# First layer's scan: the order of the y sum and the turned product on TensorE

## The chip, the cores and the metric

The kernel runs on one core of one Trainium2 chip. The metric is the device time of one execution in microseconds (us). The engines are TensorE (PE, its weight loads PEld), VectorE (DVE), ScalarE (ACT), GpSimd (POOL) and SyncE (SP, which issues the DMAs).

## The reference, cut to what matters

Four layers follow one another; the change lies in the first. It holds a selective scan over 4 images, 2 branches each, in four directions over the 4096 pixels, with 16 states for each of 128 channels:

```python
def step(h, inp):
    u_t, d_t, B_t, C_t = inp
    dA = jnp.exp(d_t[..., None] * A)
    h = dA * h + (d_t * u_t)[..., None] * B_t[:, :, None, :]
    return (h, jnp.einsum('bkdn,bkn->bkd', h, C_t))
_, ys = lax.scan(step, h0, (uT, dT, BT, CT))
```

So for each state: a decay (an exponential), a product of `delta * u` with that state's B, the scan, a product with that state's C, and the sum of these products over the 16 states, which is y.

## The kernel before, in words

`scan_stage` (lines 646 to 1035) runs once for each image and branch, 8 times. Channels lie on the 128 partitions. The 4 x 4096 pixels are cut in G = 16 groups of T = 1024, and a group has N = 16 steps, one for each state, so S = 256 steps s; below a step is named by n = s % 16. Four groups make one direction; between them the states are carried on.

The order of the work is written out by hand, engine by engine, and semaphores tie the engines together. For a step:

- ScalarE computes the decay (`decay`, line 885). For most steps it goes to PSUM (`da_ps[s % 2]`); for the steps in `ON_TURN` (1, 3, 5, 8, 10, 12, 14) to SBUF (`da_sb`, in the profile `s_gate`).
- The product with B is made in one of three ways. Steps 6 and 15 (`ON_POOL`): GpSimd (line 1024). Steps in `ON_TURN`, the turned ones: ScalarE multiplies a transposed copy of `delta * u` (`times_b_t`, line 907), and TensorE turns the result back into `da_ps[s % 2]` by 8 transposes of 128 x 128 (`turn_back`, line 790). The other steps: TensorE spreads a row of B over the partitions (`spread_b`, line 772, bf16) and VectorE multiplies (line 965).
- VectorE runs the scan (line 1006).
- ScalarE keeps the last column (`carry_on`, line 891), GpSimd multiplies the states with C (`times_c`, line 1032, into one of 4 `prod` buffers) and TensorE adds the product to y in PSUM by a multiplication with the identity (`sum_y`, line 830: two matmuls of 512 columns, which the profile records as 4).

Once for each group, for the next one: `delta_rows` on TensorE (line 765) and its copy on ScalarE (line 857), abs, exp and ln on ScalarE, a sum on VectorE (line 955), `delta * u` on GpSimd (line 1016), and `turn_du` on TensorE (line 779, 8 transposes) with its copy on ScalarE (line 897). `delta_rows`, `spread_b` and `turn_du` write the same two PSUM banks `b_ps`, so each waits (`b_ps_free`) until the one before it has been read; the list `turns` fixes their order. `turn_du` stands behind the `spread_b` of step 13 and so waits for VectorE's product of step 13; it is taken at n = 12. `delta_rows` stands behind the `spread_b` of the next group's step 0; it is taken at n = 0.

TensorE's own loop, which the change touches: at step s it takes the turns that are due, then `turn_back(s + 1)` if s + 1 is a turned step, then `sum_y(s - 4)` (LAG is 4; the sum of n = 0 is done together with that of n = 1). What they wait for:

- `turn_back(s + 1)`: ScalarE's products for it, and the scan of step s - 1, which reads the same PSUM tile.
- `sum_y(s - 4)`: the product of step s - 4 (`prod_done`), and for n = 0 that y of the group before has been read.
- A scan: its decay and its product, and for its `hs` buffer the product and the carry of four steps before.
- GpSimd's `times_c(s)`: the scan, the loaded row of C, and `y_done` of step s - 4.

GpSimd does its second multiplication of a group for a later step 15 right behind `times_c` of step 9 (line 1024), and that for step 6 behind step 0. After the last group VectorE adds y to its place (`keep_y`, line 977), and that ends the stage.

Of the kernel before, what the change touches and what calls it, by code (L numbers as in the profile page):

```python
# [187 lines left out]
def layer0(nc, A, x_in, x_out):  # L188
# [20 lines left out]
    with ExitStack() as ctx:  # L209
# [441 lines left out]
        def scan_stage():  # L651
# [11 lines left out]
            S = G * N  # L663
# [17 lines left out]
            def on_turn(s):  # L681
                return s % N in ON_TURN
# [14 lines left out]
            def turns_between(lo, hi):  # L697
                return [n for n, turn in enumerate(turns) if lo < turn[0] <= hi]

            def half_of(half):  # L700
                return slice(half * BANK, (half + 1) * BANK)
# [4 lines left out]
            def src(g, lo=0, n=T):  # L706
                k, at = pieces[g]
                return (u if k % 2 == 0 else ut)[:, at + lo:at + lo + n]
# [7 lines left out]
            def dbu_t_of(s):  # L716
                return dbu_t[:, (turn_until[s] - 1) % 2, :, :]
# [13 lines left out]
            with nc.Block() as block:  # L731
                @block.sync
                def _(sp):
                    def load_b(s):
                        at = pool_until[s] - 1
                        if at >= POOL_BUFS:
                            sp.wait_ge(st["scan_done"], pool_steps[at - POOL_BUFS] + 1)
                        sp.dma_start(dbu_of(s), row_of(s // N, s % N)).then_inc(b_loaded[at % POOL_BUFS], 16)

                    def load_split(g):  # L740
                        if g >= 2:
                            sp.wait_ge(st["b_ready"], ON_DVE * (g - 1))
                        for part in range(3):
                            sp.dma_start(split[part * 2 * N:(part + 1) * 2 * N, g % 2, :], bc_rows_of(g, part))\
                              .then_inc(split_loaded[g % 2], 16)

                    load_split(0)
                    for s in range(FETCH):
                        if on_pool(s):
                            load_b(s)  # L750
                    for s in range(S):
                        g, n = s // N, s % N
                        if s + FETCH < S and on_pool(s + FETCH):
                            load_b(s + FETCH)
                        if s >= C_BUFS:
                            sp.wait_ge(st["prod_done"], s - C_BUFS + 1)
                        sp.dma_start(cs[:, s % C_BUFS, :], row_of(g, N + n)).then_inc(c_loaded[s % C_BUFS], 16)
                        if n == 0 and g + 1 < G:
                            load_split(g + 1)

                @block.tensor
                def _(pe):
                    def delta_rows(g):
                        for j in range(2):
                            last = pe.matmul(b_ps[:, j, :], dt_comb[:, pieces[g][0], :], src(g, j * BANK, BANK),
                                             start=True, stop=True)
                        last.then_inc(st["v_ready"], 1)

                    def spread_b(s):
                        g, n = s // N, s % N  # L770
                        for j in range(2):
                            last = pe.matmul(b_ps[:, j, :], select[:, n, :], split[0:6 * N, g % 2, half_of(j)],  # L772
                                             start=True, stop=True)
                        last.then_inc(st["b_ready"], 1)

                    def turn_du(g):
                        pe.wait_ge(st["du_done"], g + 1)
                        for j in range(T // C):
                            last = pe.matmul(b_ps[:, j // 4, j % 4 * C:(j % 4 + 1) * C],
                                             du[:, g % 2, j * C:(j + 1) * C], ident[:, :],  # L780
                                             start=True, stop=True, is_transpose=True)
                        last.then_inc(st["du_turned"], 1)

                    def turn_back(s):

                        pe.wait_ge(st["dbu_t_done"], 2 * turn_until[s])
                        if s >= 2:
                            pe.wait_ge(st["scan_done"], s - 1)
                        for j in range(T // C):
                            last = pe.matmul(da_ps[s % 2][:, j // 4, j % 4 * C:(j % 4 + 1) * C],  # L790
                                             dbu_t_of(s)[:, j, :], ident[:, :],
                                             start=True, stop=True, is_transpose=True)
                        last.then_inc(st["dbu_back"], 1)

                    def b_ps_free(at):

                        if at == 0:
                            pe.wait_ge(st["delta_done"], 1)
                            return
                        key, what, n = turns[at - 1]  # L800
                        if what == "v":
                            pe.wait_ge(st["v_copied"], n + 1)
                        elif what == "l":
                            pe.wait_ge(st["delta_done"], n + 1)
                        elif what == "t":
                            pe.wait_ge(st["du_t_kept"], n + 1)
                        else:
                            pe.wait_ge(st["dbu_done"], dve_until[n])

                    def take(at):  # L810
                        key, what, n = turns[at]
                        if what == "l":
                            return
                        b_ps_free(at)
                        if what == "v":
                            delta_rows(n)
                        elif what == "t":
                            turn_du(n)
                        else:
                            if n % N == 0:  # L820
                                pe.wait_ge(split_loaded[n // N % 2], 48 * (n // N // 2 + 1))
                            spread_b(n)

                    def sum_y(s):
                        g, n = s // N, s % N
                        pe.wait_ge(st["prod_done"], s + 1)
                        if n == 0 and g >= 1:
                            pe.wait_ge(st["y_kept"], g)
                        for j in range(2):
                            last = pe.matmul(y_ps[:, j, :], ident[:, :], prod[:, s % PROD_BUFS, half_of(j)],  # L830
                                             start=(n == 0), stop=(n == N - 1))
                        last.then_inc(st["y_done"], 1)

                    delta_rows(0)
                    for at in turns_between(-N, 1):
                        take(at)
                    for s in range(S + LAG):
                        for at in turns_between(s + 1, s + 2):
                            take(at)
                        if s + 1 < S and on_turn(s + 1):  # L840
                            turn_back(s + 1)
                        n = (s - LAG) % N
                        if s >= LAG and n == 1:
                            sum_y(s - LAG - 1)
                        if s >= LAG and n != 0:
                            sum_y(s - LAG)

                @block.scalar
                def _(act):
# [305 lines left out]
        with nc.Fori(0, B) as b:  # L1155
            image_stage(b)
            with nc.Fori(0, 2) as br:
                branch_stage(br)
                scan_stage()
                output_stage()  # L1160
            finish_stage(b)
# [1401 lines left out]
```

## Time and profile before

| what | before |
|---|---|
| time, median of 3 runs | 11584.64 us (11584.51 to 11590.65) |
| the profiled execution: its own time | 11583.17 us |
| the profiled execution: its span | 11581.5 us |
| scan stages: first scan to last scan | 196.1 us to 7554.9 us, 8 stages |
| busy over the span: PE, DVE, ACT, POOL | 84%, 74%, 59%, 61% |
| mean granted TensorE clock over the span | 0.93 of full speed |

The profiled execution lies 1.5 us below the median. Shares over the span mix four layers; the rows further down are therefore cut to the scan stages. Busy times are us; "idle before" is the time in which the engine had nothing to run, with what ended it. A wait for several semaphores is put down to the one that came last. Rows of a timeline merge equal instructions that follow one another (x8 is eight records), so the start of one row to the start of the next is what the first took of the queue, where there is no idle time between.

### The profile page before, as it was taken

Reading aid. Unit: us, or ns where it says so; the run is one execution under the profiler, and the core shown is the slowest. Engines: PE = TensorE matmul, PEld = TensorE weight load, DVE = VectorE, ACT = ScalarE, POOL = GpSimd, SP = SyncE. Lnnn points to the kernel's source line nnn. Section 1 sums busy time; section 2 is a strip of 40 time slices with the busy share of each in tenths; the row PEclk is TensorE's granted clock in tenths of the full one; section 3 lists DMA queues with packets and bytes.
Section 4 is the critical chain, followed back from the end, with each engine's and each line's share of the span. In section 5 each row is a group of like instructions: output and inputs, shape, how many; then the busy total and the mean of one; then the engine's idle time right before and its main releaser. Section 6 shows DMA issues by size and latency. Waiting matters only on the chain. (4 is left out here: it accounts for less than half of the span.)

```text
span 11581.5 us, 133015 instructions
## 1 busy us (share of the span) xinstructions
PE 9707.3 (84%) x42216; PEld 5035.9 (43%) x42216; DVE 8560.1 (74%) x6674; ACT 6777.0 (59%) x14133; POOL 7091.4 (61%) x3796
## 2 busy tenths in 40 slices
PE   7887887888888688788778878879898898969997
PEld 3443443344344244344334434424333333329997
DVE  5996997799699599699869969967576666761112
ACT  4885884787688488588568868857343333330000
POOL 2994993698599199499559949935455554630000
PEclk8998998999899799899889989989898989989998
DMA  3663663565465366466445546620323232320001
GB/s 113 208 205 137 205 203 125 176 206 182 158 208 195 104 204 205 137 204 206 140 159 204 201 141 208 204 76 26 93 76 104 80 100 81 99 90 2 2 2 59
DMA packets 501075, 1599.25 MB, mean 138 GB/s; under 512 B 70928, under 2 KB 108784, under 8 KB 498936
## 3 DMA queue, kind: packets, MB, share of 16 engines
q1 hardware_dynamic: 445016, 1438.72, 36.7%
q0 software_dynamic: 55296, 151.07, 4.4%
q8 instruction: 392, 6.42, 0.2%
q14 instruction: 371, 3.04, 0.1%
HBM read 1475.00 MB, written 114.31 MB: 137 GB/s over the span
## 5 line engine op out<-in xcount | busy, mean ns | idle before, releaser
L1032 POOL TENSOR_TENSOR s_prod<-s_hs,s_cs 128x1024 f32<-128x1024 f32 x2048 | 4782.1, 2368 | 1223.4 <-DVE s_hs L1006 863.3
L830 PE MATMUL p_banks<-s_prod,s_ident 128*128 128x512 f32 x8192 | 3773.8, 599 | 0.0
L907 ACT ACTIVATE s_gate<-s_gate,s_b_cols 128x128 f32<-128x128 f32 x7168 | 2263.2, 387 | 0.3
L830 PEld LDWEIGHTS p_banks<-s_prod,s_ident 128*128 128x128 f32 x8192 | 1510.9, 193 | 1459.9 <-issue 1400.1
L1956 POOL DMA_INDIRECT s_corners<-corner_table,s_index x1152 | 1177.6, 1022 | 951.2 <-POOLq L52 451.3
L1006 DVE TENSOR_TENSOR_SCAN s_hs<-s_gate,s_carry,p_banks 128x1024 f32<-128x1024 f32 x672 | 1571.3, 2338 | 88.3 <-ACT s_gate L885 88.3
L1006 DVE TENSOR_TENSOR_SCAN s_hs<-p_banks,s_carry,s_dbu 128x1024 f32<-128x1024 f32 x672 | 1567.9, 2333 | 8.7
L885 ACT ACTIVATE p_banks<-s_work,s_a_neg 128x1024 f32<-128x1024 f32 x1152 | 1268.5, 1101 | 233.0 <-DVE s_hs L1006 221.8
L790 PE MATMUL p_banks<-s_ident,s_gate 128*128 128x128 f32 x7168 | 963.9, 278 | 478.5 <-DVE s_hs L1006 476.9
L885 ACT ACTIVATE s_gate<-s_work,s_a_neg 128x1024 f32<-128x1024 f32 x896 | 1025.3, 1144 | 381.8 <-DVE s_hs L1006 373.7
L790 PEld LDWEIGHTS p_banks<-s_ident,s_gate 128*128 128x128 f32 x7168 | 816.7, 143 | 924.6 <-ACT s_gate L907 493.2
L2217 ACT ACTIVATE s_probs<-p_banks 128x1024 f32<-128x1024 f32 x512 | 524.8, 1025 | 1072.3 <-PE p_banks L2110 1066.2
L965 DVE TENSOR_TENSOR s_dbu<-s_work,p_banks 128x1024 f32<-128x1024 f32 x896 | 1072.9, 1197 | 34.2 <-PE p_banks L772 34.2
L1991 DVE TENSOR_REDUCE s_row_max<-p_banks 128x2 f32<-128x1024 f32 x512 | 621.9, 1222 | 360.3 <-PE p_banks L2097 351.5
L772 PE MATMUL p_banks<-s_split,s_select 96*128 96x512 bf16 x1792 | 556.2, 392 | 277.9 <-DVE s_dbu L965 143.2
L2097 PE MATMUL p_banks<-s_k,s_q 32*128 32x512 f32 x2048 | 615.2, 726 | 115.3 <-DVE s_row_max L1991 80.6
L1024 POOL TENSOR_TENSOR s_dbu_pool<-s_dbu_pool,s_work 128x1024 f32<-128x1024 f32 x256 | 607.5, 2373 | 0.0
L2104 PE MATMUL p_banks<-s_q,s_k 32*128 32x512 f32 x2048 | 584.1, 646 | 6.5 <-ACT s_probs L2217 4.0
L2129 PE MATMUL p_banks<-s_probs,s_v_t 128*64 128x512 f32 x2048 | 554.2, 619 | 0.4
L2363 PE MATMUL p_banks<-s_turned,s_taps 128*128 x4536 | 519.1, 277 | 41.1 <-issue 22.2
L1006 DVE TENSOR_TENSOR_SCAN s_hs<-s_gate,p_banks 128x1024 f32<-128x1024 f32 x224 | 510.0, 2277 | 52.6 <-ACT s_gate L885 52.6
L2363 PE MATMUL p_banks<-s_lines,s_taps 128*128 x4536 | 520.9, 278 | 27.5 <-issue 21.1
(272 smaller groups left out, 12033.4 us busy)
## 6 DMA issues: line engine op xcount, KB each, us to landing
s_cs<-bc_rows SPq DMA_DIRECT2D x2048, 512.0 KB, 4.3
s_dbu_pool<-bc_rows SPq DMA_DIRECT2D x256, 512.0 KB
s_split<-bc_parts SPq DMA_DIRECT2D x384, 64.0 KB, 4.8
s_x<-x_after_layer SPq DMA_DIRECT2D x48, 512.0 KB, 6.1
s_corners<-corner_table,s_index POOLq DMA_INDIRECT x1152
corner_table<-s_corners SPq DMA_DIRECT2D x8, 2178.0 KB
s_u<-x SPq DMA_DIRECT2D x32, 512.0 KB, 6.1
gate_kept<-s_gate SPq DMA_DIRECT2D x32, 512.0 KB, 2.6
```

The costliest lines, as they stand in the source:

```text
L790: last = pe.matmul(da_ps[s % 2][:, j // 4, j % 4 * C:(j % 4 + 1) * C], dbu_t_of(s)[:, j, :], ident[:, :], start=True, stop=True, is_transp ...
L830: last = pe.matmul(y_ps[:, j, :], ident[:, :], prod[:, s % PROD_BUFS, half_of(j)], start=(n == 0), stop=(n == N - 1))
L885: act.activation(decay_of(s), delta[:, g % 2, :], ACT.Exp, scale=a_neg[:, k * N + n:k * N + n + 1]).then_inc(st["da_done"], 1)
L907: last = act.activation(dbu_t_of(s)[:, j, :], du_t[:, j, :], ACT.Identity, scale=b_col(s, j))
L965: dve.tensor_tensor(dbu_of(s), du[:, g % 2, :], flat(b_ps), ALU.mult)\
L1006: dve.tensor_tensor_scan(ordered(hs[:, s % STATES, :], g), ordered(decay_of(s), g), ordered(dbu_of(s), g), 0.0 if first else carry[:, n:n ...
L1024: pool.tensor_tensor(dbu_of(s), dbu_of(s), du[:, g % 2, :], ALU.mult)\
L1032: pool.tensor_tensor(prod[:, s % PROD_BUFS, :], hs[:, s % STATES, :], cs[:, s % C_BUFS, :], ALU.mult)\
L1956: pool.indirect_dma_start(out=corners[:, t % CORNER_BUFS, k, :], out_offset=None, in_=table[:, :], in_offset=bass.IndirectOffsetOnAxis(ap= ...
L1991: dve.tensor_reduce(row_max[:, t, j:j + 2], banks[:, row_pair(p):row_pair(p) + 2, :], AX_X, ALU.max).then_inc(st["reduced"], 1)
L2097: last = pe.matmul(banks[:, row_pair(p) + n, :], q4[on, t * C:(t + 1) * C], k4[on, piece(j + n)], start=True, stop=True)
L2363: last = pe.matmul(banks[:, n % 4, 0:HALF * W], taps[:, n_taps, tap, :], buf[:, bass.ds(before, 1), half * HALF:(half + 1) * HALF, tap:tap ...
```

## The change

In TensorE's loop `turn_back(s + 1)` moves behind the sums of the same step. Nothing else is touched; the orders of the other engines and of the DMA queues are word for word the same.

```diff
--- before.py
+++ after.py
@@ -837,13 +837,13 @@
                     for s in range(S + LAG):
                         for at in turns_between(s + 1, s + 2):
                             take(at)
-                        if s + 1 < S and on_turn(s + 1):
-                            turn_back(s + 1)
                         n = (s - LAG) % N
                         if s >= LAG and n == 1:
                             sum_y(s - LAG - 1)
                         if s >= LAG and n != 0:
                             sum_y(s - LAG)
+                        if s + 1 < S and on_turn(s + 1):
+                            turn_back(s + 1)
 
                 @block.scalar
                 def _(act):
```

TensorE from the transposes of step 12 (L790, the first row) to the `spread_b` of step 2 (L772, the last row). L830 are the sums (x2 for one step), L779 is `turn_du`, L765 `delta_rows`. Before:

```order
L790 MATMUL p_banks<-s_ident,s_gate 128x128 x8
L830 MATMUL p_banks<-s_prod,s_ident 128x512 x2
L779 MATMUL p_banks<-s_ident,s_work 128x128 x8
L830 MATMUL p_banks<-s_prod,s_ident 128x512 x2
L790 MATMUL p_banks<-s_ident,s_gate 128x128 x8
L830 MATMUL p_banks<-s_prod,s_ident 128x512 x2
L772 MATMUL p_banks<-s_split,s_select 128x512 x2
L830 MATMUL p_banks<-s_prod,s_ident 128x512 x4
L765 MATMUL p_banks<-s_u,s_dt_comb 128x512 x2
L790 MATMUL p_banks<-s_ident,s_gate 128x128 x8
L830 MATMUL p_banks<-s_prod,s_ident 128x512 x2
L772 MATMUL p_banks<-s_split,s_select 128x512 x2
```

And with the change, the same stretch:

```order
L790 MATMUL p_banks<-s_ident,s_gate 128x128 x8
L779 MATMUL p_banks<-s_ident,s_work 128x128 x8
L830 MATMUL p_banks<-s_prod,s_ident 128x512 x4
L790 MATMUL p_banks<-s_ident,s_gate 128x128 x8
L772 MATMUL p_banks<-s_split,s_select 128x512 x2
L830 MATMUL p_banks<-s_prod,s_ident 128x512 x4
L765 MATMUL p_banks<-s_u,s_dt_comb 128x512 x2
L830 MATMUL p_banks<-s_prod,s_ident 128x512 x2
L790 MATMUL p_banks<-s_ident,s_gate 128x128 x8
L772 MATMUL p_banks<-s_split,s_select 128x512 x2
```

The sum of step 7 has gone ahead of the transposes of step 12, that of step 9 ahead of those of step 14, and that of step 12 ahead of those of the next group's step 1.

The end of a stage on TensorE, from the transposes of step 12 of the last group on. Before:

```order
L790 MATMUL p_banks<-s_ident,s_gate 128x128 x8
L830 MATMUL p_banks<-s_prod,s_ident 128x512 x4
L790 MATMUL p_banks<-s_ident,s_gate 128x128 x8
L830 MATMUL p_banks<-s_prod,s_ident 128x512 x14
```

And with the change:

```order
L830 MATMUL p_banks<-s_prod,s_ident 128x512 x2
L790 MATMUL p_banks<-s_ident,s_gate 128x128 x8
L830 MATMUL p_banks<-s_prod,s_ident 128x512 x4
L790 MATMUL p_banks<-s_ident,s_gate 128x128 x8
L830 MATMUL p_banks<-s_prod,s_ident 128x512 x12
```

Behind the last transposes (step 14) stand six sums where seven stood.

## Rows read from the trace of the kernel before

**Rows 1.** Windows: stretch, length, busy PE, PEld, DVE, ACT, POOL; PEclk, DMA, GB/s

```profile
244.00:906.00 662.00, 579.34 (x2054) 290.25 (x2053) 646.78 (x352) 561.69 (x1306) 622.12 (x269) 0.98 0.61 206
```

**Rows 2.** Waits, whole execution: waiter, releaser, total us, times, longest

```profile
PE p_banks L790 <- DVE s_hs L1006: 476.9, 494, 3.1
...
POOL s_prod L1032 <- PE p_banks L830: 353.3, 218, 4.1
...
DVE s_hs L1006 <- ACT s_gate L885: 140.9, 120, 3.7
```

**Rows 3.** Timeline, VectorE, one group: start, us, operation, [idle before, releaser]

```profile
672.23 2.35 DVE L1006 TENSOR_TENSOR_SCAN s_hs<-s_gate,s_carry,p_banks 128x1024 f32<-128x1024 f32 x1 [0.92 <-ACT s_gate L885]
...
705.05 1.20 DVE L965 TENSOR_TENSOR s_dbu<-s_work,p_banks 128x1024 f32<-128x1024 f32 x1
706.16 2.35 DVE L1006 TENSOR_TENSOR_SCAN s_hs<-s_gate,s_carry,p_banks 128x1024 f32<-128x1024 f32 x1
...
710.65 2.33 DVE L1006 TENSOR_TENSOR_SCAN s_hs<-s_gate,s_carry,p_banks 128x1024 f32<-128x1024 f32 x1
712.89 1.21 DVE L965 TENSOR_TENSOR s_dbu<-s_work,p_banks 128x1024 f32<-128x1024 f32 x1
...
719.51 2.35 DVE L1006 TENSOR_TENSOR_SCAN s_hs<-s_gate,s_carry,p_banks 128x1024 f32<-128x1024 f32 x1 [0.92 <-ACT s_gate L885]
```

**Rows 4.** Timeline, TensorE, the same group

```profile
703.04 1.06 PE L790 MATMUL p_banks<-s_ident,s_gate 128*128 128x128 f32 x8 [0.68 <-DVE s_hs L1006]
703.94 1.88 PE L830 MATMUL p_banks<-s_prod,s_ident 128*128 128x512 f32 x4
706.30 1.09 PE L779 MATMUL p_banks<-s_ident,s_work 128*128 128x128 f32 x8 [0.48 <-DVE s_dbu L965]
707.23 1.88 PE L830 MATMUL p_banks<-s_prod,s_ident 128*128 128x512 f32 x4
708.95 1.04 PE L790 MATMUL p_banks<-s_ident,s_gate 128*128 128x128 f32 x8
709.82 1.88 PE L830 MATMUL p_banks<-s_prod,s_ident 128*128 128x512 f32 x4
711.54 0.60 PE L772 MATMUL p_banks<-s_split,s_select 96*128 96x512 bf16 x2
711.98 3.60 PE L830 MATMUL p_banks<-s_prod,s_ident 128*128 128x512 f32 x8
715.41 1.88 PE L765 MATMUL p_banks<-s_ut,s_dt_comb 128*128 128x512 f32 x4
717.13 1.04 PE L790 MATMUL p_banks<-s_ident,s_gate 128*128 128x128 f32 x8
718.00 1.88 PE L830 MATMUL p_banks<-s_prod,s_ident 128*128 128x512 f32 x4
```

**Rows 5.** Timeline, ScalarE, the same group

```profile
717.33 1.12 ACT L857 ACTIVATE s_work<-p_banks,s_dt_b 128x1024 f32<-128x1024 f32 x1 [1.77 <-PE p_banks L765]
718.35 1.13 ACT L885 ACTIVATE s_gate<-s_work,s_a_neg 128x1024 f32<-128x1024 f32 x1
```

**Rows 6.** Timeline, GpSimd, the same group

```profile
702.70 2.38 POOL L1024 TENSOR_TENSOR s_dbu_pool<-s_dbu_pool,s_work 128x1024 f32<-128x1024 f32 x1
```

**Rows 7.** Timeline, end of the last scan stage

```profile
7550.63 1.07 PE L790 MATMUL p_banks<-s_ident,s_gate 128*128 128x128 f32 x8 [1.11 <-DVE s_hs L1006]
7551.54 12.18 PE L830 MATMUL p_banks<-s_prod,s_ident 128*128 128x512 f32 x28
...
7547.01 13.93 POOL L1032 TENSOR_TENSOR s_prod<-s_hs,s_cs 128x1024 f32<-128x1024 f32 x6
...
7563.76 1.22 DVE L977 TENSOR_TENSOR s_pad_t<-s_pad_t,p_banks 128x1024 f32<-128x1024 f32 x1 [6.55 <-PE p_banks L830]
```

**Rows 8.** Windows, the group behind

```profile
727.60:731.00 3.40, 1.41 (x9) 0.86 (x8) 3.40 (x3) 3.40 (x8) 3.40 (x2) 1.00 0.54 198
731.00:734.40 3.40, 3.26 (x5) 1.47 (x6) 3.40 (x3) 1.64 (x4) 0.70 (x1) 0.50 0.66 230
```

## Prediction

> **What bounds the scan now.** I read four things in this order: the busy shares over one scan stage, the table of waits over the whole execution, the timeline of one group of 16 steps engine by engine, and the end of the last scan stage. In the stretch that holds the groups of a stage without its start and its last group, VectorE works 646.8 of 662.0 us [rows 1]: it is the bound, and only its gaps can be won. The table of waits [rows 2] gives them: 140.9 us in 120 waits, which are 15 in each of 8 stages. The longest is 3.7 us, the start of a stage. If there is one such in each stage, 112 waits are left with (140.9 - 8 x 3.7) / 112 = 1.0 us each, one to a group; in the group shown it is the 0.92 us before the scan of step 1 at 719.51 [rows 3]. TensorE's 476.9 us before the transposes of `turn_back` and GpSimd's 353.3 us behind TensorE [rows 2] are longer, but neither engine is the bound, so they are worth only what VectorE gets of them.
>
> Why does step 1 wait? Read it backwards. Its scan waits for its decay on ScalarE, at 718.35, which stands in the queue behind the copy at 717.33 of the next group's delta rows, and that behind `delta_rows` on TensorE, 715.41 to 717.29 [rows 4, 5]. TensorE has no pause from 706.30 on [rows 4]: its run starts with `turn_du`, which waits for VectorE's product of step 13 (705.05 plus 1.20) [rows 3]. So a group has two halves: VectorE without a gap from step 1 to the product of step 13, then a run of TensorE from there to step 1 of the next group.
>
> **The change part by part.** No work is added or taken away; on TensorE `sum_y(s - 4)` now stands ahead of `turn_back(s + 1)`. VectorE, ScalarE, GpSimd and the DMA queues keep their order, so no DMA is moved. One sum takes 1.72 us of the queue (709.82 to 711.54), one `turn_back` 0.87 (708.95 to 709.82) [rows 4]; both are read from start to start.
>
> *Steps 3, 8, 10 and 12: nothing.* The idle time before these transposes takes up the sum or a part of it. Step 12 shows it: the transposes wait 0.68 us for a scan and start at 703.04, and the sum behind them is done by 705.66, with TensorE idle until 706.30 [rows 4]. Step 5 has no sum ahead of it (n is 0 there). What hides these moves is the time of one scan and mostly one product on VectorE (2.24 and 1.11 us) between the scan that frees the PSUM tile and the one that needs it, against 1.72 plus 0.87 plus a drain of 0.17. With that cover gone, a step would cost what step 14 does. Step 3 is the tightest that keeps it.
>
> *Step 14: a new wait.* In front of its transposes stand `turn_du` and the sum of step 8, and TensorE comes to them at 708.95, when the wait for the scan of step 12 is already over. There is no gap that the sum of step 9 could fill: its product has been there since 702.70 [rows 6], but it cannot overtake `turn_du`, and that cannot start before 706.25. So the transposes start at 708.95 + 1.72 = 710.67 and end 1.04 later, at 711.71; with 0.04 us to the reader (ScalarE starts 717.33 after an end at 717.29) the scan of step 14, now at 710.65 with no product ahead of it, starts at 711.75: **1.10 us late**.
>
> *Step 1: another wait in place of the old one.* Up to the start of `delta_rows` TensorE does the same work as before, so 715.41 stays, and the copy and the decay stay. VectorE's product of step 16, which `delta_rows` needs, moves from 712.89 to about 714.0 and ends at 715.2, still in time. But now the sum of step 12 stands ahead of the transposes of step 1: they start at 717.13 + 1.72 = 718.85, end at 719.89, and the scan starts at 719.93 instead of 719.51. So the two waits, 1.10 less what is left of it by then, replace one of 0.92, and the group ends **0.42 us later**. What is queued behind the late scan is all of VectorE's next group; `carry_on`, the next decays and GpSimd's products wait for it in turn. GpSimd's product behind the sum of step 12 comes earlier, which is worth nothing.
>
> This pair is there for 14 groups of a stage (those followed by a group with `delta_rows`): 14 x 0.42 = 5.9 us. The 15th has the wait of step 14, with no `delta_rows` behind it to hide it in: 1.1 us. The 16th has neither, as it has no `turn_du`.
>
> *The end of a stage: a gain.* The last `turn_back` at 7550.63 waits for a scan, then seven sums run without a pause from 7551.54 for 12.18 us, and VectorE waits 6.55 us for the last [rows 7]. In the new order the sum of step 9 is done before the transposes: six sums, one less, 1.72 us. GpSimd's last product ends at 7560.9 and the last sum then needs 1.9 us, to 7562.8 at the latest, 1.0 us before the present end; if GpSimd's run moves up too, the full 1.7 comes. I take 1.7.
>
> Sum without the clock: 8 x (5.9 + 1.1 - 1.7) = 8 x 5.3 = **+42 us**.
>
> *TensorE's clock.* In the group behind the one shown the granted clock is 1.00 over 727.60 to 731.00, where TensorE works 1.41 of 3.40 us, mostly the transposes of step 5 between two pauses, and then 0.50 over the next 3.4 us [rows 8]: 1.2 instead of 2.4 GHz. Over the 662 us the mean is 0.98 [rows 1], so some 26 us at the lower level, 7 such stretches in 14 groups. They cost VectorE nothing now, as they fall where the sums have room. The change makes a second thin stretch: the sum of step 7 moves ahead of the transposes of step 12, and from 702.85 to 706.30 TensorE has 0.87 us of transposes and nothing else. What follows is exactly the run in which nothing is spare. If the clock falls there, 2.8 to 3.4 us of that run go at half speed, 1.4 to 1.7 us lost, all of it on the path. How often it does, the trace before cannot show: never gives 0, as often as now gives 7 x 1.5 x 8 = 84 us. I take 2 to a stage, since a loss of 1.5 us moves the next group's stretch: 8 x 2 x 1.5 = 24 us.
>
> The profiled execution took 11583.2 us; 11583.2 + 42 + 24 = **11649 us**. The median of the runs shown, 11584.6, stands 1.5 us above it, which I leave in the range.
>
> **Rivals.**
> 1. *The sums fill the pauses, and the wait of step 1 goes (faster).* If TensorE reached the sum of step 9 before the scan of step 12 ends, it would do it in a pause and come to `delta_rows` 1.3 us earlier. Then 0.92 x 14 x 8 = 103 us and the 14 us of the stages' ends go: 11466 us. The 476.9 us of pauses speak for it. Against it: there is no pause before the transposes of step 14 in [rows 4], because `turn_du` binds the run. It decides if that run starts at least 1.0 us earlier than at 706.30, or if the late scan of step 14 is not late.
> The Trainium skill speaks for this rival: Perfetto Trace Analysis, section Matmul Optimizations, wants matmuls executed back-to-back in batches, and its section Optimization Strategies wants the matmul engine kept as highly utilized as possible. By that rule the sum would be the one of this rival, since the pauses before the transposes shrink; by the rows it is TensorE's order within its one long run that counts, and I go by the rows.
> 2. *The two waits cancel (no change).* If the transposes of step 1 are seen by the scan as early as their queue time (719.72), or ScalarE's decay comes later for another reason, a group loses 0.2 us or nothing; with nothing the sum is 8 x (1.1 - 1.7) = -5 us, 11578 us.
> 3. *The clock falls in most groups (much slower).* 42 + 84 gives 11709 us. For it: the new thin stretch is no busier than the one behind which it falls now. Against it: each loss shifts the groups.
>
> **How the numbers follow.** Forecast 0.65, rival 1 0.06, rival 2 0.12, rival 3 0.17. About 0.2%, 23 us, is what a measurement of this kernel can tell from no change. The forecast has 42 us without any fall of the clock and 42 + 48 with four in each stage; with 0.1 us either way on a group's 0.42 (11 us in all) this is 11614 to 11684, and the range reaches to 11608 and, into rival 3, to 11692. Faster 0.06, same 0.12, slower 0.82 follow from the cases.
>
> **What the profile after would show.** Right: VectorE has two waits in a group, about 1.0 us before the scan of step 14 and 0.3 before that of step 1, both ended by TensorE's transposes instead of ScalarE; the time from one step 1 to the next is 47.7 us where it was 47.28 [rows 3]; the last wait of a stage is 4.9 us, not 6.55; a few groups are 1.5 us longer, each with the clock at 0.50 behind `turn_du`. Wrong: if step 14 starts without a wait, the main term is gone; if other turned steps wait as well (3, 8, 10, 12), the cover that I gave them was too generous, and the time is above the range.

## The result

| | median | runs from to | ratio to before | 95% interval |
|---|---|---|---|---|
| before | 11585.33 us | 11584.51 to 11590.65 | | |
| changed | 11680.2 us | 11676.36 to 11681.61 | 1.0081 | 1.0063 to 1.0099 |

The change makes the kernel 95 us slower. One execution of the changed kernel, at a mean granted clock of 0.763, took 12850.71 us; it is left out of the row and of the ratio. The profiled execution took 11681.61 us with a span of 11680.0 us, 98.5 us over the span before.

### The profile page after: what moved, and what is told of

The parts are those of the page before. It is cut to its first block and busy times, and to the rows that moved or that the text cites. A ratio compares the mean times of both kernels' runs of the same rounds, so it can differ in the third digit from the quotient of the medians.

```text
span 11680.0 us, 133015 instructions
## 1 busy us (share of the span) xinstructions
PE 9777.2 (84%) x42216; PEld 5075.1 (43%) x42216; DVE 8572.9 (73%) x6674; ACT 6791.9 (58%) x14133; POOL 7097.8 (61%) x3796
## 5 line engine op out<-in xcount | busy, mean ns | idle before, releaser
L830 PE MATMUL p_banks<-s_prod,s_ident 128*128 128x512 f32 x8192 | 3848.1, 603 | 0.1
L830 PEld LDWEIGHTS p_banks<-s_prod,s_ident 128*128 128x128 f32 x8192 | 1546.8, 194 | 1486.0 <-issue 1326.9
L790 PEld LDWEIGHTS p_banks<-s_ident,s_gate 128*128 128x128 f32 x7168 | 822.0, 143 | 747.1 <-issue 736.1
L790 PE MATMUL p_banks<-s_ident,s_gate 128*128 128x128 f32 x7168 | 962.0, 278 | 156.6 <-DVE s_hs L1006 151.3
L772 PE MATMUL p_banks<-s_split,s_select 96*128 96x512 bf16 x1792 | 552.0, 390 | 426.2 <-DVE s_dbu L965 290.7
```

## The profile after

The table of waits over the whole execution (waiter, releaser, total us, times, longest), the same lines as [rows 2]:

```profile
PE p_banks L772 <- DVE s_dbu L965: 290.7, 306, 3.9
...
PE p_banks L779 <- DVE s_dbu L965: 261.3, 120, 2.2
...
PE p_banks L790 <- DVE s_hs L1006: 151.3, 144, 3.1
...
DVE s_hs L1006 <- issue: 102.2, 178, 2.9
```

TensorE now idles 151.3 us ahead of the transposes where it idled 476.9 [rows 2]. The pauses are not filled, though: they have moved. The two waits for VectorE's product above them, ahead of the `spread_b` (L772) and of `turn_du` (L779), were much shorter before:

```profile
PE p_banks L772 <- DVE s_dbu L965: 143.2, 128, 3.9
...
PE p_banks L779 <- DVE s_dbu L965: 55.5, 120, 0.5
```

The three together were 675.6 us and are 703.3. And VectorE's scans wait more often. The list of what ended the idle time of the scans (us, times):

```profile
  issue: 102.2, 178
  ACT p_banks L885: 42.3, 15
  PE p_banks L790: 39.5, 34
  ACT s_gate L885: 29.2, 8
  POOL s_prod L1032: 14.3, 5
```

These add up to 227.5 us; before, all of it was one row, 140.9 us [rows 2]. "issue" stands where the profile shows no releaser at the wait's end. What the waits of steps 14 and 1 wait for is read from the times: each of these scans, but for step 1 of a stage's first group, starts 0.09 to 0.10 us behind the end of its transposes, while its decay has been there for 0.49 us or more. The group that answers to [rows 3], on VectorE (start, us, operation, [idle before]); its step 1 starts at 679.57:

```profile
679.57 2.35 DVE L1006 TENSOR_TENSOR_SCAN s_hs<-s_gate,s_carry,p_banks 128x1024 f32<-128x1024 f32 x1 [0.22 <-issue]
...
715.76 2.33 DVE L1006 TENSOR_TENSOR_SCAN s_hs<-p_banks,s_carry,s_dbu 128x1024 f32<-128x1024 f32 x1
719.14 2.35 DVE L1006 TENSOR_TENSOR_SCAN s_hs<-s_gate,s_carry,p_banks 128x1024 f32<-128x1024 f32 x1 [1.05 <-issue]
...
727.32 2.35 DVE L1006 TENSOR_TENSOR_SCAN s_hs<-s_gate,s_carry,p_banks 128x1024 f32<-128x1024 f32 x1 [0.22 <-issue]
```

Two waits where there was one: 1.05 us before step 14 (719.14) and 0.22 before the next step 1 (727.32). The group is 727.32 - 679.57 = 47.75 us long, before 47.28. TensorE in the same group, as [rows 4]:

```profile
710.38 1.06 PE L790 MATMUL p_banks<-s_ident,s_gate 128*128 128x128 f32 x8
713.64 1.09 PE L779 MATMUL p_banks<-s_ident,s_work 128*128 128x128 f32 x8 [2.20 <-DVE s_dbu L965]
...
718.01 1.04 PE L790 MATMUL p_banks<-s_ident,s_gate 128*128 128x128 f32 x8
...
722.75 1.89 PE L765 MATMUL p_banks<-s_ut,s_dt_comb 128*128 128x512 f32 x4
724.48 1.88 PE L830 MATMUL p_banks<-s_prod,s_ident 128*128 128x512 f32 x4
726.19 1.04 PE L790 MATMUL p_banks<-s_ident,s_gate 128*128 128x128 f32 x8
```

The run from `turn_du` (713.64) is what it was, in another order: from its start to the start of `delta_rows` 9.11 us, in [rows 4] 715.41 - 706.30 = 9.11 too. The transposes of step 14 start at 718.01 and end at 719.05, 0.09 us before the scan; those of step 1 start at 726.19 behind the sum of step 12. Ahead of `turn_du` TensorE has a pause of 2.20 us, where [rows 4] have 0.48.

In three groups of nearly every stage the wait of step 14 is longer. One of them, on TensorE and VectorE, and the windows ahead of it and over it (columns as in [rows 1]):

```profile
423.24 1.06 PE L790 MATMUL p_banks<-s_ident,s_gate 128*128 128x128 f32 x8
426.45 1.97 PE L779 MATMUL p_banks<-s_ident,s_work 128*128 128x128 f32 x8 [2.14 <-DVE s_dbu L965]
428.21 4.36 PE L830 MATMUL p_banks<-s_prod,s_ident 128*128 128x512 f32 x8
432.41 1.04 PE L790 MATMUL p_banks<-s_ident,s_gate 128*128 128x128 f32 x8
...
433.54 2.29 DVE L1006 TENSOR_TENSOR_SCAN s_hs<-s_gate,p_banks 128x1024 f32<-128x1024 f32 x1 [2.77 <-ACT p_banks L885]
...
422.70:426.00 3.30, 1.61 (x10) 0.85 (x8) 3.30 (x3) 2.87 (x7) 3.30 (x3) 1.00 0.69 248
426.00:429.40 3.40, 2.95 (x10) 2.43 (x11) 3.40 (x3) 1.62 (x4) 3.40 (x2) 0.55 0.15 55
```

From 422.7 to 426.0 TensorE has 1.61 us of work at a granted clock of 1.00; then the clock is 0.55 over the next 3.4 us, `turn_du` and a part of the two sums run at 1.2 GHz, the transposes of step 14 end at 433.45, and its scan waits 2.77 us.

The end of the last stage, as [rows 7]:

```profile
7644.20 1.06 PE L790 MATMUL p_banks<-s_ident,s_gate 128*128 128x128 f32 x8 [1.11 <-DVE s_hs L1006]
7645.10 10.74 PE L830 MATMUL p_banks<-s_prod,s_ident 128*128 128x512 f32 x24
...
7655.88 1.22 DVE L977 TENSOR_TENSOR s_pad_t<-s_pad_t,p_banks 128x1024 f32<-128x1024 f32 x1 [5.11 <-PE p_banks L830]
```

Six sums (24 records, 10.74 us) stand where seven stood (28 records, 12.18 us), and VectorE waits 5.11 us instead of 6.55.

Below, a "fall" is a stretch in which the granted clock drops to 0.50, 1.2 GHz. From VectorE's timeline I counted, for all 8 stages of this kernel and of those further down (each is described with its experiment), the time from the start of the first scan to that of the last, the waits before the scans of steps 14 and 1 (without the 3.65 us at a stage's start) and the time from the last scan's start to the last addition to y. Per stage, in us ("over 1.5" is counted over all 8 stages):

| kernel | first to last scan | waits, step 14 | waits, step 1 | end |
|---|---|---|---|---|
| before | 750.2 | none | 14 x 1.00 | 8.9 |
| changed | 762.7 | 15, sum 21.0; 23 over 1.5 us in all | 14 x 0.27 | 7.4 |
| keep12 | 762.6 | 16, sum 20.8; 29 over 1.5 us in all | 14 x 0.27 | 8.0 |
| only12 | 750.1 | none | 14 x 1.00 | 8.9 |
| keep14 | 761.0 | 2 or 3, sum 2.8 | 14 x 1.55 | 9.6 |
| keep1 | 761.4 | 15, sum 25.0; 43 over 1.5 us in all | none | 7.4 |
| filler | 759.1 | 15 x 1.08, none over 1.5 | 14 x 0.27 | 7.4 |
| keep1_filler | 753.1 | 15 x 1.08 | none | 7.4 |
| ahead | 735.2 | none | none | 7.4 |
| ahead_only | 746.1 | none | 14 x 0.68 | 8.9 |
| only14 | 752.8 | 15 x 1.08 | none | 8.4 |
| only1 | 756.7 | none | 14 x 1.46 | 8.9 |

So the changed kernel's 98.5 us are 8 x 12.5 = 100 in the groups, 8 x 1.5 = 12 off at the stages' ends, and some 10 us outside the scan stages, which the edit does not touch. That rest is 5509 us before and 5519 here, and lies between 5503 and 5521 us in the traces of the kernels of the table; its cause was not looked for.

## The experiments

All are orders of the same instructions on TensorE, except the two with added matmuls. `EARLY` lists the turned steps whose transposes stay ahead of the sum; all other turned steps are as changed. Against the kernel before:

```diff
+                        turned = s + 1 < S and on_turn(s + 1)
                         for at in turns_between(s + 1, s + 2):
                             take(at)
-                        if s + 1 < S and on_turn(s + 1):
+                        if turned and (s + 1) % N in EARLY:
                             turn_back(s + 1)
                         n = (s - LAG) % N
...
                             sum_y(s - LAG)
+                        if turned and (s + 1) % N not in EARLY:
+                            turn_back(s + 1)
```

**keep12.**

```diff
+                    EARLY = (12,)
```

> The changed kernel, but for step 12 the transposes stay ahead of the sum of step 7, as before; all other turned steps as changed. Theory (TensorE's one long run sets the group's end, and the clock falls into that run only because TensorE is nearly idle ahead of it since the sum of step 7 moved): the waits of steps 14 and 1 stay at 1.05 and 0.2 to 0.3 us, the three waits of 2.8 us in each stage go, 8 x (5.9 + 1.1 - 1.5) = 44 us over before, near 11629 us. Rival (each turned step whose transposes come later costs its share): one of seven steps taken back leaves six sevenths of 95 us, near 11667 us.

Measured: 11680.69 us, ratio 1.0086 (1.0069 to 1.0103). Both expectations miss, the theory's by 52 us. The ordinary waits are as forecast, but the long ones have not gone: 29 in the 8 stages. One of them, on TensorE and VectorE, with the window of the low clock:

```profile
422.68 1.94 PE L790 MATMUL p_banks<-s_ident,s_gate 128*128 128x128 f32 x8 [1.68 <-DVE s_hs L1010]
424.41 2.68 PE L830 MATMUL p_banks<-s_prod,s_ident 128*128 128x512 f32 x4
...
432.36 2.29 DVE L1010 TENSOR_TENSOR_SCAN s_hs<-s_gate,p_banks 128x1024 f32<-128x1024 f32 x1 [2.16 <-ACT p_banks L889]
...
422.60:426.00 3.40, 3.32 (x10) 2.44 (x11) 3.40 (x3) 3.40 (x8) 3.40 (x3) 0.50 0.54 192
```

With the sum of step 7 back behind them, the transposes of step 12 (422.68) now have the pause ahead of them, 1.68 us, as the sum of step 5 still stands ahead of the transposes of step 10 and that of step 6 is done earlier; the clock falls there, and again `turn_du` and its run are behind it. Taking one step back moved the pause by a few us and left it ahead of the run. This kernel does not separate the clock from the order; the fillers further down do.

**only12.**

```diff
+                    EARLY = (1, 3, 5, 8, 10, 14)
```

> The kernel before, with only step 12's transposes moved behind the sum of step 7. Theory: no wait of VectorE is made by the order itself, but the thin stretch of TensorE ahead of the turned product of delta times u is there; where the clock falls behind it the run comes 1.5 to 1.75 us late, 2 or 3 times in a stage: 24 to 42 us over before, 11609 to 11627 us, with long waits before the scan of step 14 or step 1 in those groups alone. If the clock never falls there, 11585 us. Rival (each turned step costs its share): 14 us over before, as a small wait before the scan of step 12 in every group.

Measured: 11585.43 us, ratio 1.000 (0.999 to 1.001): the theory's case in which the clock never falls there. Neither its 24 to 42 us nor the small wait of the rival came. On TensorE, the stretch ahead of `turn_du` and, in an earlier group, the place where the clock does fall:

```profile
703.97 1.09 PE L779 MATMUL p_banks<-s_ident,s_work 128*128 128x128 f32 x8 [1.35 <-DVE s_dbu L969]
...
493.19 1.01 PE L772 MATMUL p_banks<-s_split,s_select 96*128 96x512 bf16 x2 [1.09 <-DVE s_work L959]
```

There is a pause of 1.35 us ahead of `turn_du` (703.97) and no wait over 1.2 us behind it in any group. The clock falls ahead of the product rows of step 7 as before (493.19: 1.01 us for two matmuls that take 0.60 at full clock), where VectorE loses nothing. So step 12 alone costs nothing. The sum of step 7 does not fit in the 0.68 us of idle time that [rows 4] have ahead of these transposes; it pushes them back by some 1.0 us, and the pause behind them is 1.35 us where the changed kernel has 2.20.

**keep14.**

```diff
+                    EARLY = (14,)
```

> The changed kernel, but for step 14 the transposes stay ahead of the sum of step 9. Theory (the end of TensorE's run decides, and the wait of step 14 is time that step 1 would have lost anyway): no wait before step 14 except where the clock falls, 1.3 us before step 1 in 14 groups, the group as long as with the change; 1.1 us less for the 15th group and 1.5 us more at the stage's end: 11680 to 11685 us. Rival (the new wait of step 14 is the loss): 15 x 1.1 x 8 = 132 us less than the change, at or below the time before.

Measured: 11676.58 us, ratio 1.0083 (1.0066 to 1.0100). The rival is out: step 14 waits in 2 or 3 groups of a stage only, and the kernel is as slow as the changed one. The time is lost at step 1, on VectorE:

```profile
729.70 2.35 DVE L1010 TENSOR_TENSOR_SCAN s_hs<-s_gate,s_carry,p_banks 128x1024 f32<-128x1024 f32 x1 [1.38 <-ACT s_gate L889]
```

1.38 us in an ordinary group. The row names ScalarE, but the transposes of step 1 end 0.09 us before this scan starts and the decay 0.49 us before. What ends a group is the end of TensorE's run. The falls have not gone either: in 21 groups of the 8 stages the clock falls in the run, and these are the ones in which step 14 waits.

**keep1.**

```diff
+                    EARLY = (1,)
```

> The changed kernel, but for step 1 the transposes stay ahead of the sum of step 12. Theory: the wait of step 14 stays at 1.05 us, and the scan of step 1 then follows with a wait near 0: a group is 0.1 us longer than before instead of 0.4. 8 x (14 x 0.14 + 1.1 - 1.5) = 13 us and the falls of the clock, 2 or 3 in a stage at 1.75 us, 28 to 42 us: 11625 to 11640 us. Rival (the new wait of step 14 is the loss, step 1 has no part in it): as slow as the change, 11680 us.

Measured: 11655.98 us, ratio 1.0062 (1.0045 to 1.0079), between the two expectations. Step 1 waits for nothing, as the theory has it, and an ordinary wait of step 14 is 1.05 us; but the long ones are 43 where I had put 2 or 3 to a stage. An ordinary group's wait and a long one on VectorE:

```profile
482.20 2.35 DVE L1010 TENSOR_TENSOR_SCAN s_hs<-s_gate,s_carry,p_banks 128x1024 f32<-128x1024 f32 x1 [1.05 <-issue]
...
578.48 2.35 DVE L1010 TENSOR_TENSOR_SCAN s_hs<-s_gate,s_carry,p_banks 128x1024 f32<-128x1024 f32 x1 [2.62 <-ACT p_banks L889]
```

The ordinary waits hold and the number of falls does not: both expectations miss the time.

**filler.** Two matmuls with a matrix of zeros go into TensorE's pause, in 15 of a stage's 16 groups; they add nothing to y.

```diff
+                        if s % N == 12 and s // N + 1 < G:
+                            for j in range(2):
+                                pe.matmul(y_ps[:, j, :], zeros[:, :], u[:, half_of(j)], start=False, stop=False)
                         for at in turns_between(s + 1, s + 2):
                             take(at)
```

> The changed kernel with two more matmuls of 512 columns (with a matrix of zeros, added to y) in TensorE's pause ahead of the turned product of delta times u, in 15 groups of a stage: 1.72 us of work in a pause of 2.2 us, which delays nothing. Theory (the clock falls into the run because of that pause): the 23 waits of 2.8 us before step 14 shrink to 1.05, all groups have the length 47.1 to 47.8 of those without a fall, 23 x 1.75 = 40 us less than the change: 11635 to 11645 us. Rival (the clock falls at that place whatever is done ahead of it): as many long waits, 11680 us.

Measured: 11653.64 us, ratio 1.0057 (1.0040 to 1.0073), some 9 us above the theory's range and 27 below its rival. The group of the long wait above, on TensorE and VectorE:

```profile
422.95 1.88 PE L842 MATMUL p_banks<-s_u,s_zeros 128*128 128x512 f32 x4
425.25 1.09 PE L781 MATMUL p_banks<-s_ident,s_work 128*128 128x128 f32 x8 [0.42 <-DVE s_dbu L970]
...
430.75 2.29 DVE L1011 TENSOR_TENSOR_SCAN s_hs<-s_gate,p_banks 128x1024 f32<-128x1024 f32 x1 [1.17 <-issue]
```

The pause is filled (422.95), `turn_du` takes 1.09 us instead of 1.97, and step 14 waits 1.17. No wait of step 14 is over 1.2 us in any stage. It is 27 us faster than the changed kernel by adding work, which shows the clock's part; that it is not 40 has one visible reason, a new wait of 1.5 us before step 3 of the last group, in 6 of 8 stages:

```profile
917.93 0.61 PE L774 MATMUL p_banks<-s_split,s_select 96*128 96x512 bf16 x2 [2.29 <-DVE s_dbu L970]
918.37 3.56 PE L832 MATMUL p_banks<-s_prod,s_ident 128*128 128x512 f32 x4
921.73 1.10 PE L792 MATMUL p_banks<-s_ident,s_gate 128*128 128x128 f32 x8
...
922.92 2.35 DVE L1011 TENSOR_TENSOR_SCAN s_hs<-s_gate,s_carry,p_banks 128x1024 f32<-128x1024 f32 x1 [1.49 <-issue]
```

The clock falls behind a pause of 2.29 us there (0.50 from 918.4 to 921.8), and the sum of step 14 (3.56 us for four records) stands ahead of the transposes of step 3, which leaves them late. That is the step that the prediction called the tightest. It makes up for some 9 of the missing 13 us.

**keep1_filler.** The same two matmuls in keep1.

> The same two matmuls in the kernel that keeps step 1's transposes ahead of the sum of step 12. Theory: its 43 long waits before step 14 shrink to 1.05 us each, 68 us less: 11585 + 13 = 11598 us, at most 11605. Rival (falls come back elsewhere in the run until the groups have their mean length of 47.8 us again): near 11655 us.

Measured: 11598.85 us, ratio 1.0014 (1.0004 to 1.0023), as the theory has it and 57 us less than keep1. The rival is out: without the pause the falls do not come back into the run. Taking step 1 back is worth 55 us between the two kernels with fillers (11653.64 to 11598.85), and only 24 us between the two without (11680.2 to 11655.98), where more falls took the rest.

**only14 and only1.**

```diff
+                    EARLY = (1, 3, 5, 8, 10, 12)
```

> The kernel before, with only step 14's transposes moved behind the sum of step 9. Theory: step 14 waits 1.05 us (1.14 with what the next instruction no longer overlaps) in 15 groups, step 1 then waits for nothing, a group is 0.1 to 0.15 us longer, and the end of a stage is 1.5 us shorter: 8 x (2.0 + 1.1 - 1.5) = 13 us over before, near 11599 us. TensorE is not idle for long ahead of its run here, since the other sums stay behind their transposes, so no fall of the clock delays it. Rival (falls of the clock come into the run by themselves as soon as a group is longer): 11620 us or more, with waits of 2.8 us.

Measured: 11599.81 us, ratio 1.0011 (1.0002 to 1.0021). The waits are 15 of 1.08 us and none at step 1, and none is long.

```diff
+                    EARLY = (3, 5, 8, 10, 12, 14)
```

> The kernel before, with only step 1's transposes moved behind the sum of step 12. Theory: these transposes end TensorE's run 0.4 us later than ScalarE's decay is there, so the wait before step 1 is 1.3 us instead of 0.9 in 14 groups, nothing else changes: 8 x 5.9 = 47 us over before, near 11632 us. Rival (the copy of the delta rows sets step 1's start, and the transposes have room): 11585 us.

Measured: 11640.54 us, ratio 1.0046 (1.0029 to 1.0063). The wait before step 1 is 1.38 us in an ordinary group, 1.46 in the mean, where it was 1.00; the stage is 6.5 us longer. The theories had 11599 and 11632 us. Each by itself, with a pause of only some 0.5 us ahead of the run, costs what its waits say.

**ahead.** As changed, but step 1's transposes stay ahead (`EARLY = (1,)`), and the sum of step 8 goes ahead of `turn_du`:

```diff
+                        sum_first = s % N == 12 and s < S
+                        if sum_first:
+                            sum_y(s - LAG)
                         for at in turns_between(s + 1, s + 2):
                             take(at)
...
-                        if s >= LAG and n != 0:
+                        if s >= LAG and n != 0 and not sum_first:
                             sum_y(s - LAG)
```

> As the change, but step 1's transposes stay ahead of the sum of step 12, and the sum of step 8 goes ahead of the turned product of delta times u, into the pause. Theory (the length of TensorE's run from that product to the delta rows sets the wait of a group): the run is shorter by one sum of 1.72 us, so step 14's transposes are in time behind the sum of step 9, the delta rows start as soon as VectorE's product of the next step 0 allows, and step 1 waits for nothing: 14 x 1.08 = 15 us less in a stage and 1.5 at its end, 8 x 16.6 = 133 us less than before, 11452 us, to 11480 with falls of the clock. Rival (it is the late transposes of the turned steps that cost, wherever they are): slower than before.

Measured: 11447.55 us, ratio 0.9881 (0.9864 to 0.9897): 138 us less than before, where the theory had 133 and the rival a slower kernel. TensorE's run and VectorE behind it:

```profile
693.16 1.88 PE L830 MATMUL p_banks<-s_prod,s_ident 128*128 128x512 f32 x4
695.52 1.09 PE L779 MATMUL p_banks<-s_ident,s_work 128*128 128x128 f32 x8 [0.48 <-DVE s_dbu L972]
...
703.37 1.99 PE L765 MATMUL p_banks<-s_ut,s_dt_comb 128*128 128x512 f32 x4 [0.29 <-DVE s_dbu L972]
...
705.49 2.33 DVE L1013 TENSOR_TENSOR_SCAN s_hs<-p_banks,s_carry,s_dbu 128x1024 f32<-128x1024 f32 x1
707.73 2.33 DVE L1013 TENSOR_TENSOR_SCAN s_hs<-s_gate,s_carry,p_banks 128x1024 f32<-128x1024 f32 x1
```

The sum of step 8 (693.16) is done before `turn_du` could start (695.52). The run to `delta_rows` is one sum shorter, and at 703.37 TensorE even waits 0.29 us for VectorE. The scan of step 1 (707.73) follows the one before it without a pause. In no group of a stage is there a wait left before a scan, except the 3.65 us at the start.

**ahead_only.** Only the sum of step 8 moves (`EARLY` holds all seven turned steps).

> The kernel before with one move: the sum of step 8 ahead of the turned product of delta times u; all transposes stay ahead of the sums. Theory: TensorE reaches that sum at 705.66 and ends it 1.1 us behind the time at which the turned product could start, so the run is shorter by 1.72 and starts 1.1 later, and the transposes of step 14 now wait 0.3 us for their scan: 0.3 us to a group are won, 8 x 14 x 0.31 = 35 us, 11550 us. Rival (the sum in the pause brings the whole 0.9 us): 11480 us.

Measured: 11547.26 us, ratio 0.9964 (0.9950 to 0.9978). The theory's 11550 us holds. The wait before step 1 goes from 1.00 to 0.68 us in the mean: 14 x 8 x 0.32 = 36 us, against a measured 38.

## Why the prediction was right, and where not

The forecast was 11649 us, slower, in a range of 11608 to 11692; measured are 11680.2, inside the range and 31 us above the forecast. The mechanism of the two waits is the one that the runs show. The distance comes from three terms that were each too small: some 8 us in the groups and stage ends, 16 us in the clock and 10 us outside the stages, together a little more than the 31. Point by point:

- *VectorE is the bound and TensorE's run ends the group.* Shown. keep14 gives the time at step 1 that the changed kernel loses at step 14; ahead shortens the run by one sum, and all waits go.
- *Step 14: 1.10 us late.* An idle time of 1.05, in the three kernels that swap it without a long pause 1.08 in the mean. With an idle time goes the overlap of some 0.09 us that back-to-back instructions have (a scan takes 2.33 us and the next starts 2.24 behind it), so 1.14.
- *Step 1: the group 0.42 us longer.* An ordinary group is 47.75 instead of 47.28 us long, 0.47 more. only1 shows the late transposes alone.
- *Steps 3, 8, 10 and 12 cost nothing.* They have no waits in the changed kernel. Step 3 has one in filler, where the clock is low.
- *Stage end: 1.7 us less.* 1.5.
- *Sum without the clock, 42 us.* The groups of filler, without its wait of step 3, are 759.1 - 750.2 - 6/8 x 1.6 = 7.7 us longer in a stage, less 1.5: 8 x 6.2 = 50 us.
- *The clock, 24 us.* This is the term that was mis-sized most: 2 falls to a stage at 1.5 us were forecast, and there are 23 in all, each some 1.7 us longer than the ordinary wait (2.77 against 1.05 to 1.17): 40 us. The step that failed is "I take 2 to a stage, since a loss of 1.5 us moves the next group's stretch": it had no row behind it, and that the range held is owed to its width here, up to four falls in each stage.
- *How often the clock falls now.* The prediction read 7 low stretches off the mean of 0.98 in the first stage. The trace before has 6 there and 2 to 4 in each of the other seven stages, 28 in all, from step 1 of the second group to step 1 of the last; the changed kernel has 47. "As often as now" would have been 28 x 1.5 = 42 us and not the 84 of rival 3, which is close to the 40 that came.
- *Where the thin stretch comes from.* The prediction put it down to the sum of step 7 moving ahead of the transposes of step 12. That is not enough: only12 makes this one move, has a pause of 1.35 us and no fall in the run. And it is not needed: keep12 takes it back and has 29 long waits. The pause ahead of the run is long only with the earlier sums moved as well.
- Some 10 us more lie outside the scan stages, which no step of the prediction had; no run shows their cause.
- *Rival 1* was out for the stated reason: there is no pause before step 14's transposes that the sum could use. The place where a sum fits is one instruction group earlier, ahead of `turn_du`, and there it does bring what the rival promised.

The Trainium skill, Perfetto Trace Analysis, section Optimization Strategies, wants the matmul engine kept as highly utilized as possible. Over the scan stages, from the first scan to the last addition to y, these traces agree with it: TensorE is busy 6134 of 7368 us before (83.3%), 6195 of 7460 with the change (83.0%) and 6198 of 7230 in ahead (85.7%). The change shortened one kind of pause, ahead of the transposes, and lengthened others. What told the kernels apart is whether the run that VectorE waits for got shorter, and the pauses of one row of the table of waits do not show that.

Open: why the falls in the run number 23, 29 and 43 in the changed kernel, keep12 and keep1, and why none reaches the run in only12, only14 and only1. The idle time just ahead of the run differs: it is 2.1 to 2.2 us in ordinary groups of the changed kernel, keep14 and keep1, and 1.7 us ahead of the transposes of step 12 in keep12; it is 1.2 to 1.4 us in only12 and some 0.5 us in only14, only1, ahead and the two kernels with fillers. That the fillers take the falls out of the run is shown; how often one comes was counted, not explained.

## What to carry to other kernels

In an in-order queue, look for the run without a pause that ends at the engine that binds, and ask of a reordering only whether it makes that run shorter or puts something later in it. Work that was moved into pauses far from that run brought nothing here; it moved the idle time to a place just ahead of the run, and behind it the clock fell in 23 groups. Move into the pause right ahead of the run what would otherwise stand in it: here one sum, which with the other moves made the kernel 1.2% faster.

## What the runs showed of the hardware

- Adding 1.7 us of useless matmuls to 15 of the 16 groups of a stage made the kernel faster, by 27 us over the changed one and by 57 us over keep1, as TensorE's clock no longer fell to 1.2 GHz in the run that VectorE waits for. In the group shown the 8 transposes of `turn_du` took 1.97 us without the two matmuls, at a granted clock of 0.55 over 3.4 us, and 1.09 with them.
- With falls in the run, the mean group came out nearly the same in four orders. From step 1 of group 1 to step 1 of group 14 in the first stage it is (871.52 - 249.78) / 13 = 47.83 us with the change, and by the same count 47.80 in keep12 and 47.81 in keep14; in keep1, by step 14 of groups 0 and 14, it is (911.82 - 242.88) / 14 = 47.78. The ordinary groups are not the same: without falls in the run the groups of filler have 47.57 and those of keep1_filler 47.20. An ordinary group is 47.4 us in keep1 and 47.75 in the other three, and keep1 has the most long waits, 43. So more than half of what taking step 1 back is worth (24 of 55 us came) was hidden by falls until the fillers took them out of the run. That the length is nearly common was measured, in the first stage (keep12 has 47.69 in its seventh, with two long waits); why was not.
